# ScalarE takes part of the first stage, the chunk's last steps and a separate bank pair for the last row in a two-part graph network

## What was changed

In the first stage ScalarE subtracts the mean and applies relu for the first 24 of 32 blocks, as the pieces of x arrive, and VectorE does so for the last eight; the division by the deviation moves into later scalars and into the copies of h1, which become four per chunk. The products with the bias columns become a 129th column of the weights, in this stage and in the chunks. TensorE runs idle products at the start, between the embed products and before the aggregation. In a chunk's chain the separate bias products go, x is added within the scaling, and the high halves and normalised rows are made by ScalarE behind the next chunk's copy. In the last chunk two pauses move into the Newton steps. The last row adds up in two banks of its own; VectorE's order at the end is changed, the last row's division is done by VectorE, and SyncE stores the last chunk. The diff, cut to its core:

```diff
-    WARM = 10
+    WARM = 18
+    FILL = 2
+    XS_LATE = 6
+    WAKE = 10
...
-        gb_ps = acc_ps[:, 0, 0:NB]
-        w_ps = s_ps[:, 0, 0:CH].rearrange("p (b f) -> p b f", f=F)
+        g_ps = [s_ps[:, i, :].rearrange("p (k n) -> p k n", k=2)[:, :, 0:2 * PW] for i in range(2)]
+        wide_ps = [s_ps[:, i, :].rearrange("p (k n) -> p k n", k=2)[:, :, 0:2 * PW] for i in range(2)]
+        h1_ps = wide_ps + [acc_ps[:, 2:4, 0:2 * PW]]
+        idle_ps = acc_ps[:, 1, 0:P]
+        w_ps = wide_ps[0]
         xt_ps = s_ps[:, 1, 0:CH]
-        ht_ps = [acc_ps[:, 2 + i, :] for i in range(2)]
-        rows_ps = s_ps[:, 0, CH:2 * CH].rearrange("p (b f) -> p b f", f=F)
-        rows_last_ps = acc_ps[:, 2, :].rearrange("p (b f) -> p b f", f=F)
-        w_last_ps = acc_ps[:, 3, :].rearrange("p (b f) -> p b f", f=F)
+        ht_ps = [acc_ps[:, i, :] for i in (0, 2, 3)]
...
+        last_own_ps = s_ps[:, 1, :].rearrange("p (k n) -> p k n", k=2)[:, :, 0:2 * PW]
...
+            sp.wait_ge(out_ready, NC)
+            sp.dma_start(out_v[:, ds((NC - 1) * CB, CB), :], x_sb[:, ds((NC - 1) * CB, CB), :])\
+                .then_inc(last_stored, 16)
+            sp.wait_ge(last_stored, 16)
...
+            def idle_products(n):
+                for _ in range(n):
+                    nc.tensor.matmul(idle_ps, ident[:, :], ident[:, :], start=True, stop=True)
             def h_transposes(r):
-                pe.wait_ge(xs_ready, r + 1)
-                wait(pe, ht_copied, r - 1)
-                for b in range(CB):
-                    last = nc.tensor.transpose(ht_ps[r % 2][:, ts(b, P)], scr_b[:, r * CB + b, :], ident[:, :])
+                if r < XS_LATE:
+                    pe.wait_ge(xs_ready, r + 1)
+                else:
+                    pe.wait_ge(xs_late, r + 1 - XS_LATE)
+                wait(pe, ht_copied, r - 2)
+                for b in range(CB):
+                    last = nc.tensor.transpose(ht_ps[r % 3][:, ts(b, P)], scr_b[:, r * CB + b, :], ident[:, :])
                 last.then_inc(ht_done, 1)
+            idle_products(WAKE)
             h_transposes(0)
             for r in range(NC):
                 if r + 1 < NC:
                     h_transposes(r + 1)
+                if r == 0:
+                    pe.wait_ge(web_made, 1)
                 pe.wait_ge(ht_copied, r + 1)
                 wait(pe, g_copied, r - 1)
                 for b in range(CB):
-                    last = nc.tensor.matmul(g_ps[r % 2][:, b, :], ht_sb[:, ts(r * CB + b, P)], w1[:, 0:F],
-                                            start=True, stop=True)
+                    last = nc.tensor.matmul(g_ps[r % 2][:, b // 2, ts(b % 2, PW)], ht_sb[:, ts(r * CB + b, P)],
+                                            w1[:, 0:PW], start=True, stop=True)
                 last.then_inc(g_done, 1)
-                if r == 0:
-                    pe.wait_ge(web_made, 1)
-                for b in blocks(r):
-                    last = nc.tensor.matmul(gb_ps[:, b:b + 1], ht_sb[:, ts(b, P)], web[:, :], start=True, stop=True)
-                last.then_inc(gb_done, 1)
-            pe.wait_ge(weights_in, 16 * 5)
+                idle_products(FILL)
...
-            for _ in range(WARM):
-                nc.tensor.matmul(acc_ps[:, 1, 0:P], ident[:, :], ht_sb[:, 0:P], start=True, stop=True)
+            idle_products(WARM)
...
-                if x.n == r.first:
+                if x.n == r.first and x.row != LAST_ROW:
                     wait(pe, total_made, x.row)
+                own_ps = own_of(x.row)
...
+            def x_rows(i):
+                act.wait_ge(means_made, i + 1)
+                for r in range(i * NC // XP, (i + 1) * NC // XP):
+                    for b in blocks(r):
+                        last = nc.scalar.activation(scr_b[:, b, :], x_sb[:, b, :], ACT.Relu, bias=small[:, 7, b:b + 1])
+                    last.then_inc(xs_ready, 1)
+            def h_out(r):
                 act.wait_ge(ht_done, r + 1)
-                nc.scalar.activation(ht_sb[:, ds(r * CH, CH)], ht_ps[r % 2], ACT.Relu).then_inc(ht_copied, 1)
-                if r:
-                    g_out(r - 1)
-            log_terms(sm(4, NB), sm(5, NB), sm(6, NB))
+                nc.scalar.activation(ht_sb[:, ds(r * CH, CH)], ht_ps[r % 3], ACT.Copy).then_inc(ht_copied, 1)
+            x_rows(0)
+            h_out(0)
+            x_rows(1)
+            h_out(1)
+            x_rows(2)
+            g_out(0)
+            for r in range(2, NC):
+                h_out(r)
+                if r == NC - 1:
+                    log_terms(sm(4, NB), sm(5, NB), sm(6, NB))
+                g_out(r - 1)
             g_out(NC - 1)
             on(ACT.Tanh, sm(5, NB), sm(4, NB))
-            for r in range(NC // 2):
+            for r in range(5):
                 h1_out(r)
             log_terms(sm(4, NB), sm(5, NB), sm(6, NB))
-            for r in range(NC // 2, NC):
+            for r in range(5, NC):
...
+            def rows_out(c):
+                act.wait_ge(asked, (c + 1) * ASKS_CHUNK + start)
+                nc.scalar.activation(src[0][:, ds(c * CB, CB), F:2 * F], t2[:, :, :], ACT.Copy, scale=FS)\
+                    .then_inc(told, 1)
+                act.wait_ge(scaled, c + 1)
+                for b in range(CB):
+                    last = nc.scalar.activation(t3[:, b, :], t2[:, b, :], ACT.Copy, scale=chunk_scale[:, b:b + 1])
+                last.then_inc(xn_ready[0], 1)
...
+                if not first:
+                    rows_out(c - 1)
...
-            step(V.tensor_scalar(sm(0, NB), mean_var[:, :, 1], LN_EPS, None, ALU.add))
-            inv_sqrt(sm(1, NB), sm(0, NB), sm(2, NB))
-            for r in range(NC):
+                step(ins)
+                if i + 1 < XP:
+                    q = slice(these[0], these[-1] + 1)
+                    V.tensor_scalar(small[:, 7, q], mean_var[:, q, 0], -1.0, None, ALU.mult).then_inc(means_made, 1)
+                if i == 0:
+                    dve.wait_ge(embed_in, 16 * 2)
+                    V.scalar_tensor_tensor(bsq[:, :], w1[:, 0:F], 1.0, eb[:, :], ALU.mult, ALU.mult,
+                                           accum_out=web).then_inc(web_made, 1)
+            for r in range(XS_LATE, NC):
                 for b in blocks(r):
-                    ins = V.tensor_scalar(scr_b[:, b, :], x_sb[:, b, :], mean_var[:, b, 0:1], small[:, 1, b:b + 1],
-                                          ALU.subtract, ALU.mult)
-                ins.then_inc(xs_ready, 1)
-            dve.wait_ge(xs_ready, NC)
+                    ins = V.tensor_scalar(scr_b[:, b, :], x_sb[:, b, :], mean_var[:, b, 0:1], 0.0,
+                                          ALU.subtract, ALU.max)
+                ins.then_inc(xs_late, 1)
...
+            for i, (w, column) in enumerate(((w1[:, ds(PW, F)], w1[:, PW + F:2 * PW]), (w2[:, 0:F], w2[:, F:PW]))):
+                dve.wait_ge(web_made, i + 3)
+                V.scalar_tensor_tensor(bsq[:, :], w, 1.0, lb[:, :], ALU.mult, ALU.mult,
+                                       accum_out=column).then_inc(web_made, 1)
+            step(V.tensor_scalar(sm(0, NB), mean_var[:, :, 1], LN_EPS, None, ALU.add))
+            inv_sqrt(ext[:, :], sm(0, NB), sm(2, NB))
+            V.tensor_tensor(sm(3, NB), ext[:, :], ext[:, :], ALU.mult)
+            dve.wait_ge(xs_ready, XS_LATE)
+            dve.wait_ge(xs_late, NC - XS_LATE)
             for b in range(NB):
-                ins = V.scalar_tensor_tensor(v_sb[:, b, :], scr_b[:, b, :], 0.0, scr_b[:, b, :],
-                                             ALU.max, ALU.mult, accum_out=hh[:, b:b + 1])
+                ins = V.scalar_tensor_tensor(v_sb[:, b, :], scr_b[:, b, :], 1.0, scr_b[:, b, :],
+                                             ALU.mult, ALU.mult, accum_out=hh[:, b:b + 1])
             step(ins)
+            V.tensor_tensor(hh[:, :], hh[:, :], sm(3, NB), ALU.mult).then_inc(deviations_made, 1)
+            dve.wait_ge(deviations_made, 1)
...
-            def chunk_bias(c):
-                for b in range(CB):
-                    ins = V.scalar_tensor_tensor(t2[:, b, :], t1[:, b, :], 1.0, lb[:, :], ALU.mult, ALU.mult,
-                                                 accum_out=small[:, 9, b:b + 1])
-                step(ins)
...
-            def chunk_sum():
-                for b in range(CB):
-                    ins = V.tensor_scalar(t2[:, b, :], lb[:, :], small[:, 13, b:b + 1], None, ALU.mult)
+                norm(sm(0, 2 * CB), sm(1, 2 * CB), squares, EPS, 2 * CB, meanwhile=meanwhile)
+            def chunk_sum(c):
+                for b in range(CB):
+                    ins = V.scalar_tensor_tensor(t1[:, b, :], t1[:, b, :], small[:, 12, b:b + 1],
+                                                 x_sb[:, c * CB + b, :], ALU.mult, ALU.add)
                 step(ins)
...
-                step(V.tensor_tensor(t1[:, :, :], x_sb[:, ds(c * CB, CB), :], t1[:, :, :], ALU.add))
...
-                norm(sm(4, CB), sm(1, CB), lengths, EPS, CB)
```

(112 more changed lines are left out.)

101 lines of the change are left out of this document (52 added, 49 removed).

## The computation

```python
h = jnp.maximum(_layernorm(x), 0.0)
# first part
v = log_map_zero(h_add(h_mul(h, embed), embed_bias))      # h_mul(x, W) = exp_map_zero(log_map_zero(x) @ W)
neigh = exp_map_zero(adj @ v)
x = x + h_add(h_mul(concatenate((h, neigh), axis=1), layer), layer_bias)
h = jnp.maximum(_layernorm(x), 0.0)
# second part, twice
def agnn(x, a, beta):
    x_norm = x / clip(norm(x), 1e-12)
    scores = where(a > 0, beta * (x_norm @ x_norm.T), -1e9)
    return softmax(scores) @ x
h = leaky(agnn(h, adj, beta1)); h = leaky(agnn(h, adj, beta2))
x = x + h
```

## Where the time went without the edit

| | |
|---|---|
| time, median of 3 (range) | 981.88 us (978.26 to 982.6) |
| the profiled execution: its time, its span | 978.14 us, 976.6 us |
| TensorE busy | 929.2 us, 95% |
| VectorE busy | 818.8 us, 84% |
| ScalarE busy | 511.2 us, 52% |
| granted clock, mean | 0.989 |
| chain that ended last | PE 69%, DVE 22%, issue 5%, ACT 3%, DMA 1% |

### One profiled run, no edit

One profiled execution on the slowest core, in us unless ns is written; L12 is line 12 of the kernel. 1 busy time (PEld: TensorE's weight loads), 2 busy tenths in 40 slices (PEclk: granted clock), 3 DMA queues, 4 the chain that ended last, 5 costly groups with the idle time before them and its releaser, 6 DMA issues.

```text
span 976.6 us, 22955 instructions
## 1 busy us (share of the span) xinstructions
PE 929.2 (95%) x9012; PEld 695.3 (71%) x9012; DVE 818.8 (84%) x2110; ACT 511.2 (52%) x756; POOL 8.0 (1%) x21
## 2 busy tenths in 40 slices
PE   2989999999996999999999999999999999999996
PEld 2944444444444878888888888778888888888885
DVE  7891888888889987888989898998778887888887
ACT  1711122212126685766656667787565565656564
POOL 0000000000000000000000000000000000000000
PEclk9899999999998999999999999999999999999999
DMA  8338988888861445565465555545565655665630
GB/s 301 143 118 285 307 285 287 277 295 283 301 229 44 174 173 207 196 246 212 179 235 192 222 217 193 180 167 217 197 217 198 246 197 204 221 232 189 246 142 36
DMA packets 29971, 207.26 MB, mean 212 GB/s; under 512 B 3632, under 2 KB 4272, under 8 KB 5296
## 3 DMA queue, kind: packets, MB, share of 16 engines
q1 hardware_dynamic: 28224, 203.44, 57.6%
q0 software_dynamic: 640, 2.10, 0.5%
q10 hardware_dynamic: 1008, 0.33, 0.1%
HBM read 203.75 MB, written 2.10 MB: 211 GB/s over the span
## 4 chain that ended last, share of the span: by engine, by line
PE 69%; DVE 22%; issue 5%; ACT 3%; DMA 1%; DVEq 0%; POOL 0%; SPq 0%; POOLq 0%
PE s_ps L622 17%; PE s_ps L608 10%; PE acc_ps L469 6%; PE acc_ps L675 6%; PE acc_ps L671 6%; PE acc_ps L673 6%; PE acc_ps L652 5%; PE acc_ps L648 5%; PE acc_ps L650 5%; DVE small L1132 1%; DVE small L1134 1%; DVE small L1133 1%; DVE work L1647 1%; ACT work L990 1%; PE s_ps L427 1%
## 5 line engine op out<-in xcount | busy, mean ns | idle before, releaser
L990 ACT ACTIVATE work<-s_ps,beta_bias,beta_scale 128x1024 f32<-128x1024 f32 x144 | 173.4, 1204 | 217.0 <-PE s_ps L622 216.9
L469 PE MATMUL acc_ps<-ring,set 128*128 128x512 f32 x512 | 223.8, 596 | 3.2 <-DVE set L1245 3.2
L1665 DVE SCALAR_TENSOR_TENSOR h_all<-ring,s_ps 128x1024 f32<-128x1024 f32 x112 | 136.7, 1221 | 65.5 <-PE s_ps L608 64.3
L469 PEld LDWEIGHTS acc_ps<-ring,set 128*128 128x128 f32 x512 | 96.8, 191 | 120.3 <-issue 117.6
L1647 DVE TENSOR_TENSOR work<-work 128x1024 f16<-128x1024 f32 x96 | 132.5, 1380 | 5.4 <-ACT work L1000 5.4
L1000 ACT ACTIVATE work<-work 128x1024 f16<-128x1024 f32 x96 | 131.5, 1369 | 3.2 <-DVE work L1655 0.2
L1655 DVE SCALAR_TENSOR_TENSOR work<-ring,work 128x1024 f32<-128x1024 f32 x96 | 116.8, 1217 | 0.0
L622 PE MATMUL s_ps<-xt 128*128 128x512 f16 x432 | 106.4, 382 | 3.8 <-ACT work L990 3.0
L622 PE MATMUL s_ps<-set 128*128 128x512 f16 x432 | 105.0, 379 | 0.5 <-ACT work L990 0.5
L671 PE MATMUL acc_ps<-set,work 128*128 128x129 f16 x576 | 102.4, 219 | 2.7 <-DVE accs L1682 2.7
L671 PE MATMUL acc_ps<-src,work 128*128 128x129 f16 x576 | 103.5, 220 | 1.4 <-DVE work L1655 1.4
(11 more groups left out here) (260 smaller groups left out, 1723.2 us busy)
## 6 DMA issues: line engine op xcount, KB each, us to landing
ring<-in_adj_t SPq DMA_DIRECT2D x192, 1024.0 KB, 5.0
x_sb<-in_x SPq DMA_DIRECT2D x4, 512.0 KB, 7.2
out<-x_sb POOLq DMA_DIRECT2D x8, 256.0 KB, 2.8
w<-in_layer ACTq DMA_DIRECT2D x2, 64.0 KB, 8.1
w<-in_embed ACTq DMA_DIRECT2D x1, 64.0 KB, 4.2
eb<-in_embed_bias ACTq DMA_DIRECT2D x1, 64.0 KB, 6.9
lb<-in_layer_bias ACTq DMA_DIRECT2D x1, 64.0 KB, 7.9
beta<-in_beta ACTq DMA_DIRECT2D x2, 0.5 KB, 7.2
```

The source lines that it names most:

```text
L469: last = nc.tensor.matmul(agg, v_sb[:, jb, :], ring[:, k, b, :], start=jb == 0, stop=jb == NB - 1)
L990: nc.scalar.activation(values[x.n % VR], score_ps, ACT.Exp, bias=beta_bias[:, x.la:x.la + 1], scale=beta_scale[:, x.la:x.la + 1]).then_inc ...
L1665: V.scalar_tensor_tensor(turned[x.off % MR].rearrange("p (b j) -> p b j", b=CB), ring[:, x.mir_tile % AR, :, ds(x.h * HB * P, HB * P)], 0. ...
```

## Forecast, written ahead of the run

VectorE was taken to bound the first stage and the stretch behind 300 us, TensorE 95 to 240 us. Terms of 6, 1.5, 2.5 and 1.5 us sum to 11.5 off 981.88: 970.5 us, between 964 and 977.

## Timing with the edit

Faster: a run takes 1.5% less time than it did.

The changed kernel takes 965.15 us (median of 4 runs, 964.96 to 965.61) against 980.07 us beside it (median of 4, 977.52 to 982.6): a ratio of 0.9849, 95% interval 0.9827 to 0.987, so 1.5% faster. The kernel before spreads far more than the changed one: 17 further runs of it, taken beside the experiments, lie between 976.74 and 982.31 us. Its profiled execution took 978.14 us with a span of 976.6 us, the profiled one of after 965.16 us with 963.5 us: 13.1 us are to be found between these two traces. The rest of the 14.9 us between the medians is that spread: the profiled execution of before lies 1.9 us under its median.

What follows compares the result with a forecast made beforehand.

Steps and rivals of the forecast that it cites:

- The first stage: Before the aggregation: giving ScalarE 24 of VectorE's 32 blocks takes about 6 us off VectorE's path; 6 us counted.
- ScalarE's last copy of the embed product: First stage: done at 41.5 us before the change; ScalarE's own path was forecast to end near 35 us.
- passes the lead on one for one: Behind the first stage: TensorE, busy for all of 95 to 240 us, moves the end as much as the start.
- The clock: Start of the aggregation: granted clock of 0.86 between 58 and 70 us rises through more idle products, about 1.5 us.
- The chunks' chain: Behind 300 us: the last chunk loses bias products, bias rows and addition of x, less a low part; 2.5 us.
- The bias rows and the addition of x: Last chunk: their removal from VectorE's chain counts within the 2.5 us put on that chunk.
- The chunks' shorter chain brings nothing where TensorE is full: Chunks during the aggregation: the shorter chain gains nothing there and counts only behind 300 us.
- The end: Last row: last mask before the totals, one pass over 512 columns gone, SyncE issuing the store; about 1.5 us.
- the leaky step of the row before: Kernel's end: this step still stands ahead of the last row, given as a reason for about 1.5 us there.
- The sum: Whole kernel: 11.5 us off 981.88 us, about 970.5 us; chance 0.86 of faster by over 0.5%.
- the other side: ScalarE's queue blocks, h1 copies delay the aggregation some 8 us, pauses starve TensorE: about 987 us; chance of slower 0.04.

## Looking back

### Why the prediction was right in its sum, and where its steps were wrong

The two traces lie 13.1 us apart. The main cause is the shorter first stage, with 5.93 us; 1.69 us come from the clock at the start of the aggregation, 3.24 us from the chain of the chunks and 2.2 us from the end. A lead below is how much earlier an event comes after the change.

**The first stage: right in its cause, its size in part luck.** The prediction took 6 us off VectorE's path by giving ScalarE 24 of 32 blocks. The aggregation starts 5.93 us earlier (57.41 to 51.48 us). With those 24 blocks given back to VectorE alone, it started at 56.09 us and the kernel took 970.03 us against 965.15, so the blocks that moved are worth 4.61 us of the 5.93. The other 1.32 us come from the rest of the stage, to which the prediction gave nothing. One part of it can be seen: without the division VectorE made all 32 blocks in 6.36 us in that run, against 8.28 before. No run priced the parts of these 1.32 us one by one. ScalarE's last copy of the embed product was forecast near 35 us and ended at 35.5 us. That TensorE, full behind this stage, passes the lead on one for one also held: the run with the blocks given back was 4.61 us late at the aggregation, 4.61 us late at the first pair's scores, and 4.9 us at the end.

**The clock: right in size, wrong in its reason.** The prediction gave 1.5 us to a clock that holds at the aggregation, "as more idle products stand before" it. The aggregation's first 72 matmul records took 31.14 us instead of 32.83, so 1.69 us. Before, TensorE was idle for 3.24 us ahead of the aggregation, and the granted clock was at half, 1.2 GHz, for some 3 us soon behind its start:

```profile
57.41 32.83 PE L469 MATMUL acc_ps<-ring,set 128*128 128x512 f32 x72 [3.24 <-DVE set L1245]
```
```profile
58.00:60.00 2.00, 2.00 (x4) 0.79 (x3) 2.00 (x10) 0.00 (x0) 0.00 (x0) 0.51 0.02 4
```

The changed kernel and all six variants of it that were run took 31.14 us for these records in their traces, so with the change the fall is gone; of the kernel before there is one trace. But with 10 idle products ahead of the aggregation, as before the change, instead of 18, TensorE idled 3.41 us and the clock still held. The number of idle products ahead of the aggregation alone does not explain it, and that the term came out was luck. The Trainium skill, "TensorE: Matmul & The Clock Gate", section "What's actually happening", says of the window in which the chip watches TensorE that it is free-running and "doesn't reset when your kernel starts". If so, like gaps may end differently. The two gaps here, 3.24 and 3.41 us, agree with that; they do not prove it, and what moved the fall is left open.

**The chunks' chain: size near by luck, place wrong.** The prediction gave 2.5 us to the last chunk's own shorter chain, and nothing to the chunks that run while TensorE sums. Measured are 3.24 us between the first pair's scores (lead 7.63 us) and the turning of the last chunk's rows (lead 10.87 us), and they came from the chunks before. VectorE's chains of two chunks and of the last one start here, before the change and then, for the last chunk, after it:

```profile
239.53 0.16 DVE L1139 TENSOR_SCALAR small<-small 128x4 f32<-128x4 f32 x1
...
268.99 0.16 DVE L1139 TENSOR_SCALAR small<-small 128x4 f32<-128x4 f32 x1
...
298.58 0.17 DVE L1139 TENSOR_SCALAR small<-small 128x4 f32<-128x4 f32 x1
```
```profile
287.55 0.17 DVE L1209 TENSOR_SCALAR small<-small 128x4 f32<-128x4 f32 x1 [0.76 <-ACT accs L855]
```

Before, a chunk took VectorE 29.46 us (239.53 to 268.99), 0.8 us of short waits included and none between two chains. That is longer than TensorE's 29.24 us for a chunk, so VectorE came to the last chunk late. The shorter chains brought it there 11.03 us earlier, 3.40 us beyond the lead that it had. In the last chunk 1.39 us went back, by the rows on account of the low 16-bit half that VectorE now makes there, the bias column and a wait, which left 9.64 us. Then 1.26 us came again where the last chunk's bias products had stood: the low halves behind them came at 304.17 us instead of 315.07, a lead of 10.90 us. The bias rows and the addition of x, which stood in the prediction's sum too, moved nothing more: 10.87 us at the end of that chunk. So the last chunk by itself gained nothing: from the start of VectorE's chain to the turning of its rows it took 62.69 us before and 62.85 us after. Before the change the clock was at half there too, from about 304 to 310 us, but VectorE, which set the pace, did not wait in that time.

That the chunks before carry the gain is shown by a run: with 2.85 us of VectorE passes put into chunks 0 to 6 only, and with ScalarE taking the lengths that VectorE waits for ahead of other work, the kernel took 967.82 us, 2.7 us more, and VectorE's last chain started 2.83 us later. That order of ScalarE's work without the passes cost nothing (965.10 us).

**What the prediction did not see: a ring.** "The chunks' shorter chain brings nothing where TensorE is full" is true of TensorE's pace there, but the change needs the shorter chain. The high halves and normalised rows of a finished chunk went to ScalarE, behind its copy of the next chunk's sum and ahead of the next chunk's row lengths, and VectorE's next chain waits for those lengths. So VectorE's chain (26.56 us, from 260.23 to 286.79) and about 2.6 us of ScalarE's work stand in one ring, which must fit into TensorE's 29.24 us. It fits with 0.1 us to spare: ScalarE's rows end at 258.88 us, and at 258.98 us the product is there from which it takes the lengths. With 2.85 us of passes on VectorE in chunks 0 to 6 a chunk took 31.36 us, and the kernel 979.05 us, as long as before the change. With the same passes and ScalarE's lengths ahead of its rows it was 967.82 us. The order alone, without the passes, gave 965.10 us: the ring costs the changed kernel nothing, but it is its edge.

**The end: right in kind, short in size.** Forecast were 1.5 us, measured 2.2 (the lead grows from 10.87 to 13.1 us). The last mask ahead of the totals, with the last row's own banks, gave 1.3 us at the last total: with the shared banks, the old order and ScalarE's division put back, the last row's total started 1.39 us later and the kernel took 966.10 us. VectorE's tail behind the total then gave 0.3 us back, from 3.67 us (968.51 to 972.18) to 3.99 us (956.38 to 960.37), because the leaky step of the row before stands in it, as the prediction said. The rest is the store's change of queue. VectorE's last sum of x before the change was

```profile
971.49 0.69 DVE L1694 TENSOR_TENSOR x_sb<-x_sb,h_all 128x512 f32<-128x512 f32 x1
```

and from its end to the end of the span it took 4.4 us; after the change it is 3.1 us, so 1.3 us less. The run with the old order put back and the store left with SyncE had the old tail of 3.67 us and 3.2 us behind it, so the store is worth this much without the other changes of the end. The prediction gave one figure for the whole end, so which part it held too small is not known. The Trainium skill, "DMA: Bandwidth & Descriptors", section "Issuing engine by pattern", calls the queues of SyncE and ScalarE generally faster than GpSimd's. The trace agrees with these 1.3 us, and it shows a part of them: GpSimd's issue came 0.73 us behind VectorE's end, SyncE's 0.03 us.

**The sum and the other side.** 11.5 us were forecast and 13.1 us are in the traces. That is 1.6 us of the way from the 970.5 us forecast to 965.15 us; the other 3.7 us are the starting point, for 981.88 us is the median of three runs that spread over 4.3 us, while the profiled one took 978.14 us. The prediction named three ways to a loss: a blocked queue of ScalarE in the first stage, slower copies of h1 there, and pauses that starve TensorE in the last chunk. ScalarE did wait, 3.59 us until 32.08 us, for a value that VectorE made late; but VectorE was busy with its own steps until 35.4 us, and ScalarE's last copy of the embed product, at 35.5 us, held it for only 0.16 us. The copies of h1, four for one, ended at 50.6 us, ahead of the aggregation. The rearranged pauses of the last chunk cost next to nothing, as its 62.85 us against 62.69 show, although TensorE was no busier: 22.90 of 30 us from 289.1 us on, against 23.85 in the same part of the chunk before (300 to 330 us), where part of its time was at half clock.

### What to carry to other kernels

Work moved off the engine that sets a stage's time is worth its whole length where the next stage is full (here 4.61 us at the start of the aggregation were 4.9 us at the end), and the lead can be followed event by event through two traces. Work moved to an idle engine may close a ring with the engine it came from: add up one turn of that ring and compare it with the time of the engine that should set the pace, since the ring here fits by 0.1 us and cost 11 us when 2.85 us were added. Put what the next turn waits for (here the lengths) ahead of what only must be ready later (the rows).

### What the runs showed of the hardware that was not expected

In these traces a fall of the granted clock to half had no fixed price. With 10 idle products ahead of the aggregation the clock was at half from about 299 to 306 us, where TensorE had work waiting, and the last chunk's rows were turned 1.72 us later than in the changed kernel, whose clock stayed full there. With the last row put back into the shared banks it was at half for longer, from about 291 to 300 us, but VectorE, which set the pace there, was not held up, and those rows were turned at 350.45 us against 350.40. With only ScalarE's lengths taken first it was at half from about 291 to 295 us, and they were turned at 350.40 us. And an idle stretch of 3.41 us ahead of the aggregation left the clock up where one of 3.24 us at the same place, before the change, did not.
